# One transformer-like block pair: gathered tokens arrive already split into high and low part

## The chip, the core and the metric

The kernel runs on one core of one Trainium2 chip. The metric is the device time of one execution in microseconds, and lower is better.

## The reference

Two layers run one after the other on x (4 x 512 tokens of 128 numbers, float32). Each layer normalises x, and adds to x an attention-like part and a mixture-of-experts part of the normalised rows. The change touches layer 0's experts, of which each token uses two of eight:

```
xn = _layernorm(x, axis=-1)
x  = x + attn0(xn) + ffn0(xn)        # layer 0
# ffn0: N = 2048 tokens, E = 8 experts, TOP_K = 2, F = 352
top_logits, idx = top_k(logits, 2);  scores = softmax(top_logits)
h1 = x_rep @ w1[e].T;  a, g = split(h1, 2)
he = silu(a) * g @ w2[e].T           # for the tokens whose expert is e
out = sum over the two chosen experts of scores * he
```

Layer 1 (a state-space scan and 64 small experts) follows in the same program and is not touched.

## The kernel before

**Precision.** A product that has to keep float32 precision is done with numbers split in two: hi is the value rounded to the short multiply format, lo is the rest. Three matmuls (hi by hi, hi by lo, lo by hi) then give one product.

**Front, up to about 90 us.** VectorE writes the normalised rows into `rows` (L844, 128 partitions by 16 tiles by 128). TensorE turns them, and all queries, keys, gates and routing come from them. Meanwhile the eight experts' weights are loaded by SyncE (`load_expert`), turned on TensorE (`turn_expert`, L1254, L1258), copied by ScalarE (`copy_expert`, L605 to L610) and split by GpSimd (`split`, L476 and L477, one pair for each expert, then `e_split`). After expert 3's load SyncE waits for `rows` and writes them to DRAM as `normed` (L418). ScalarE writes the turned rms-normalised rows `xr_hi` (L634) after `copy_expert(4)`, and VectorE `xr_lo` (L912). VectorE ranks the tokens by expert, and a table `token` says which 128 tokens each of NTILE = 39 tiles holds, padded so that a tile has one expert.

**Tile loop, about 90 to 225 us.** Every engine runs its own program with its own order over the same iteration number n, from -2 to 41. In iteration n:

- TensorE: `turn_x(n+2)` transposes a gathered tile into the one bank X_BANK (L1322); `hidden(n)` reads the tile's expert number into a register and does six matmuls (L1333, L1336, L1339); `turn_hidden(n-2)` does three transposes (L1349); `output(n-3)` does three matmuls of a float32 pair each (L1360, six records).
- ScalarE: `tile_silu(n-1)`, `copy_x(n+2)` (L696), `copy_hidden(n-2)` (L710), `weigh_out(n-3)` (L719, writes `t_out`), and parts of layer 0's attention. Iteration 14 also has the block of angles (`ANGLES_AT`).
- VectorE: `gate(n-1)` (L1084), `split_x(n+2)` (L1076), and most of layer 0's attention, four blocks begun at iterations 0, 9, 19 and 28.
- GpSimd: it does not follow n. First it issues `AHEAD` = 10 gathers `fetch(0)` to `fetch(9)` (L496). Then, for each tile n, `send(n)` waits for `t_out` of tile n and scatters it to DRAM (L508), and `fetch(n + AHEAD)` follows in the same program.

`turn_x(n)` waits for tile n's gather and for `xt_lo` of tile n-1, since both halves are read out of X_BANK. Gathered tiles lie in a ring of `XRING` = 12. After the loop the two contributions of each token are read back, and layer 1 begins.

The lines of GpSimd's loop, from which the order above comes:

```
for n in range(AHEAD):
    fetch(n)
...
for n in range(NTILE):
    send(n)
    if n + AHEAD < NTILE:
        fetch(n + AHEAD)
```

Of the kernel before, what the change touches and what calls it, by code (L numbers as in the profile page):

```python
# [13 lines left out]
P = 128  # L14
# [24 lines left out]
def program(nc, x, wq, wk, wv, wa, wg, wo, rms_scale, wqkv, w1, w2, A_log, B_mat, C_mat, D_vec, W_dt, b_dt,  # L39
# [25 lines left out]
    NTILE = NTOK * TOPK // P + E0 - 1  # L65
    XRING, ORING, TRING, AHEAD = 12, 4, 3, 10
    NSEL = TOPK * NT
# [8 lines left out]

    normed = nc.dram_tensor("normed", (NTOK, D), F32).ap()
    parts = nc.dram_tensor("parts", (NTOK * TOPK + NTILE * P, D), F32).ap()

    with ExitStack() as ctx:  # L80
# [3 lines left out]
        def sem(name):  # L84
            return ctx.enter_context(nc.semaphore(name))
# [46 lines left out]
        loaded = over(base, nc.sbuf_base)  # L132
        x_tile = [loaded(f"x_tile_{r}", [P, D]) for r in range(XRING)]
        base = here()
        xn_hi = sb("xn_hi", [P, NTOK], F32R)
        xn_lo = sb("xn_lo", [P, NTOK], F32R)
        in_tiles = over(base, nc.sbuf_base)
        xt_hi = [in_tiles(f"xt_hi_{r}", [P, P], F32R) for r in range(TRING)]
        xt_lo = [in_tiles(f"xt_lo_{r}", [P, P], F32R) for r in range(TRING)]
        t_sil = [in_tiles(f"t_sil_{r}", [P, F]) for r in range(2)]  # L140
# [5 lines left out]
        xr_hi = sb("xr_hi", [P, NTOK], F32R)  # L146
        xr_lo = sb("xr_lo", [P, NTOK], F32R)
        both = over(base, nc.sbuf_base)("both", [P, NT, TOPK, P])
        turning = over(base, nc.sbuf_base)
# [119 lines left out]
        x_tile_in = [sem(f"x_tile_in{r}") for r in range(XRING)]  # L269
        x_turned, x_hi_ready, x_lo_ready = sem("x_turned"), sem("x_hi_ready"), sem("x_lo_ready")  # L270
        h0_made, sil_ready, gated, h_turned = sem("h0_made"), sem("sil_ready"), sem("gated"), sem("h_turned")
# [99 lines left out]
        def _(sp):  # L371
# [41 lines left out]
            for e in range(2, E0):  # L413
                sp.wait_ge(e_turned, 2 * (e - 2) + 2)
                load_expert(e, e % 2)
                if e == 3:
                    sp.wait_ge(tok_ready, NT)
                    sp.dma_start(normed.rearrange("(c p) d -> p c d", p=P), rows[:, :, :]).then_inc(normed_out, 16)  # L418
            sp.dma_start(rout_raw[:, :], router_w).then_inc(late_in, 16)
# [33 lines left out]
        def _(pool):  # L453
# [26 lines left out]
            split(proj_raw[:, :, :], proj_hi[:, :, :], proj_lo[:, :, :])  # L480
            pool.nop().then_inc(weights_split, 1)
            for e in range(E0):
                pool.wait_ge(e_copied, 2 * e + 1)
                split(e_t[e % 2][:, :], w_hi[:, e, :], w_lo[:, e, :])
                pool.nop().then_inc(e_split, 1)
# [6 lines left out]
            def fetch(n):  # L492

                if n >= XRING:
                    pool.wait_ge(x_turned, n - XRING + 1)
                pool.indirect_dma_start(  # L496
                    out=x_tile[n % XRING][:, :], out_offset=None, in_=normed,
                    in_offset=bass.IndirectOffsetOnAxis(ap=token[:, n:n + 1], axis=0)).then_inc(x_tile_in[n % XRING], 16)
# [85 lines left out]
        def _(act):  # L584
# [45 lines left out]
            act.activation(rsm[:, 1, :, :], rsm[:, 1, :, :], ACT.Exp).then_inc(r0_exp, 1)  # L630
            copy_expert(4)
            for b in range(NBLK):
                act.wait_ge(turned, NBLK + b + 1)
# [57 lines left out]
            def copy_x(n):  # L691

                act.wait_ge(x_turned, n + 1)
                if n >= TRING:
                    act.wait_ge(h0_made, n - TRING + 1)
                act.activation(xt_hi[n % TRING][:, :], ps[X_BANK][:, 0:P], ACT.Copy).then_inc(x_hi_ready, 1)  # L696

# [120 lines left out]
        def _(dve):  # L818
# [253 lines left out]

            def split_x(n):

                dve.wait_ge(x_hi_ready, n + 1)
                dve.tensor_tensor(xt_lo[n % TRING][:, :], ps[X_BANK][:, 0:P], xt_hi[n % TRING][:, :].bitcast(F32),  # L1076
                                  ALU.subtract).then_inc(x_lo_ready, 1)

            def gate(n):
# [8 lines left out]
            for n in range(-2, NTILE + 2):  # L1088
                if 0 <= n - 1 < NTILE:
                    gate(n - 1)  # L1090
                if n + 2 < NTILE:
                    split_x(n + 2)
                for name, b in FR_BESIDE.get(n, ()):
# [136 lines left out]
        def _(pe):  # L1230
# [86 lines left out]
            def turn_x(n):  # L1317

                pe.wait_ge(x_tile_in[n % XRING], 16 * (n // XRING + 1))
                if n >= 1:  # L1320
                    pe.wait_ge(x_lo_ready, n)
                pe.transpose(ps[X_BANK][:, 0:P], x_tile[n % XRING][:, 0:D], ident[:, :]).then_inc(x_turned, 1)  # L1322

            def hidden(n):

                e = expert_of(n)
                pe.wait_ge(x_lo_ready, n + 1)
                if n >= 2:
# [3 lines left out]
                for c in range(2):  # L1332
                    pe.matmul(acc[c], xt_hi[n % TRING][:, :], w_hi[:, e, half[c]].rearrange("p a f -> p (a f)"),  # L1333
                              start=True, stop=False)
                for c in range(2):
                    pe.matmul(acc[c], xt_hi[n % TRING][:, :], w_lo[:, e, half[c]].rearrange("p a f -> p (a f)"),  # L1336
                              start=False, stop=False)
                for c in range(2):
                    ins = pe.matmul(acc[c], xt_lo[n % TRING][:, :], w_hi[:, e, half[c]].rearrange("p a f -> p (a f)"),  # L1339
                                    start=False, stop=True)  # L1340
# [191 lines left out]
```

## Time and profile before

| | |
|---|---|
| median of 3 runs | 465.62 us (464.61 to 467.44) |
| the profiled execution's own time | 465.31 us |
| its span, first to last instruction | 463.5 us |
| TensorE busy | 340.7 us (74%) |
| VectorE busy | 348.2 us (75%) |
| ScalarE busy | 260.6 us (56%) |
| GpSimd busy | 244.0 us (53%) |
| mean granted TensorE clock | 0.884 |

The span is the time from the first instruction to the last. The execution's own time is 1.8 us longer. Busy shares are averages over the whole span, in which the front, the tile loop and layer 1 have different limits.

### The profile page before, as it was taken

Reading aid. Unit: us, or ns where it says so; the run is one execution under the profiler, and the core shown is the slowest. Engines: PE = TensorE matmul, PEld = TensorE weight load, DVE = VectorE, ACT = ScalarE, POOL = GpSimd, SP = SyncE. Lnnn points to the kernel's source line nnn. Section 1 sums busy time; section 2 is a strip of 40 time slices with the busy share of each in tenths; the row PEclk is TensorE's granted clock in tenths of the full one; section 3 lists DMA queues with packets and bytes.
Section 4 is the critical chain, followed back from the end, with each engine's and each line's share of the span. In section 5 each row is a group of like instructions: output and inputs, shape, how many; then the busy total and the mean of one; then the engine's idle time right before and its main releaser. Section 6 shows DMA issues by size and latency. Waiting matters only on the chain.

```text
span 463.5 us, 5776 instructions
## 1 busy us (share of the span) xinstructions
PE 340.7 (74%) x1491; PEld 243.5 (53%) x1491; DVE 348.2 (75%) x619; ACT 260.6 (56%) x436; POOL 244.0 (53%) x254
## 2 busy tenths in 40 slices
PE   0846879758885987979207919969797797797883
PEld 0536659437775876868104514536455454454442
DVE  5779998887984878846198775938678688688674
ACT  1477663556467356474406584384764865865820
POOL 3465400613773676853750066016497787787750
PEclk9987685958998899999757965997999999999997
DMA  6375100100111113120420000005757757668574
GB/s 173 93 201 140 28 0 2 40 17 20 45 46 30 36 46 86 47 41 23 131 87 0 0 0 2 0 0 114 136 115 136 147 113 149 130 121 158 115 151 110
DMA packets 36212, 35.09 MB, mean 76 GB/s; under 512 B 12165, under 2 KB 30838, under 8 KB 36182
## 3 DMA queue, kind: packets, MB, share of 16 engines
q0 software_dynamic: 7104, 21.90, 23.2%
q1 hardware_dynamic: 29078, 12.84, 10.3%
q8 instruction: 14, 0.23, 0.2%
q14 instruction: 16, 0.13, 0.1%
HBM read 13.29 MB, written 4.65 MB: 39 GB/s over the span
## 4 chain that ended last, share of the span: by engine, by line
PE 34%; DVE 22%; POOL 20%; issue 12%; ACT 7%; DMA 3%; DVEq 0%; SPq 0%; POOLq 0%; ACTq 0%
POOL state L561 10%; PE psum L1360 6%; POOL xn_tok L565 4%; PE psum L1333 4%; POOL g_hi L574 3%; PE psum L1373 3%; PE psum L1349 3%; PE psum L1339 2%; PE psum L1336 2%; PE psum L292 2%; PE psum L1427 2%; DVE res L1103 2%; PE psum L294 2%; PE psum L293 2%; DVE rows L844 1%
## 5 line engine op out<-in xcount | busy, mean ns | idle before, releaser
L1196 DVE TENSOR_TENSOR_SCAN state<-dec,win_t 128x1024 f32<-128x1024 f32 x32 | 73.4, 2293 | 20.8 <-ACT dec L794 20.8
L561 POOL TENSOR_SCALAR state<-state,ssm_cb 128x1024 f32<-128x1024 f32 x32 | 50.0, 1562 | 47.9 <-DVE state L1196 45.1
L803 ACT ACTIVATE sil<-psum,vec_t 128x512 f32<-128x512 f32 x64 | 43.2, 688 | 47.6 <-PE psum L294 37.1
L508 POOL DMA_INDIRECT parts<-t_out,part x39 | 40.6, 1041 | 47.5 <-ACT t_out L719 41.4
L1482 PE MATMUL psum<-hid,g_w 128*128 128x512 f32 x128 | 61.6, 595 | 0.0
L1205 DVE TENSOR_TENSOR hid<-sil,psum 128x512 f32<-128x512 f32 x64 | 41.8, 677 | 14.4 <-ACT sil L803 12.5
L292 PE MATMUL psum<-xn_hi,g_hi 128*128 128x512 f32 x64 | 39.7, 621 | 15.6 <-ACT sil L803 15.6
L496 POOL DMA_INDIRECT x_tile<-normed,token x39 | 42.8, 1096 | 13.2 <-issue 11.3
L1084 DVE TENSOR_TENSOR t_hid<-t_sil,psum 128x352 f32<-128x352 f32 x39 | 20.3, 521 | 27.5 <-ACT t_sil L703 23.5
L710 ACT ACTIVATE t_hid_t<-psum 128x384 f32<-128x384 f32 x39 | 19.2, 492 | 37.2 <-PE psum L1349 37.2
L1360 PE MATMUL psum<-w_out,t_hid_t 128*128 x234 | 36.2, 292 | 1.3 <-ACT t_out L719 1.0
L565 POOL DMA_DIRECT2D xn_tok<-state x32 | 28.7, 896 | 10.1 <-POOL state L561 9.8
L1474 PE MATMUL psum<-cw_hl,sel_now 128*128 128x512 f32 x64 | 26.6, 416 | 8.7 <-DVE hid L1205 8.7
L1333 PE MATMUL psum<-w_hi,xt_hi 128*128 x78 | 24.7, 400 | 11.1 <-issue 11.0
L1360 PEld LDWEIGHTS psum<-w_out,t_hid_t 128*128 128x128 f32 x234 | 30.2, 197 | 4.2 <-issue 2.5
L1482 PEld LDWEIGHTS psum<-hid,g_w 128*128 128x128 f32 x128 | 24.5, 191 | 15.0 <-issue 11.5
L794 ACT ACTIVATE dec<-dt_t,ssm_a 128x2044 f32<-128x2044 f32 x16 | 31.1, 1992 | 0.1
L292 PEld LDWEIGHTS psum<-xn_hi,g_hi 128*128 128x128 f32 x64 | 12.4, 195 | 30.8 <-ACT sil L803 23.9
L293 PE MATMUL psum<-xn_hi,g_lo 128*128 128x512 f32 x64 | 26.0, 406 | 0.0
L294 PE MATMUL psum<-xn_lo,g_hi 128*128 128x512 f32 x64 | 25.8, 404 | 0.0
L1240 PE MATMUL psum<-ident,xn_tok 128*128 128x128 f32 x32 | 6.7, 383 | 23.0 <-DVE xn_tok L1116 23.0
L1322 PE MATMUL psum<-ident,x_tile 128*128 128x128 f32 x39 | 11.7, 300 | 15.4 <-DVE xt_lo L1076 14.0
(308 smaller groups left out, 884.1 us busy)
## 6 DMA issues: line engine op xcount, KB each, us to landing
xn_tok<-state POOLq DMA_DIRECT2D x32, 512.0 KB, 4.5
e_raw<-in_L_ffn_w SPq DMA_DIRECT2D x16, 128.0 KB, 2.2
both<-parts SPq DMA_DIRECT2D x4, 512.0 KB, 5.4
e_raw<-in_L_ffn_w SPq DMA_DIRECT2D x8, 176.0 KB, 2.6
res<-in_L_attn_x SPq DMA_DIRECT2D x4, 256.0 KB, 3.9
normed<-rows SPq DMA_DIRECT2D x1, 1024.0 KB, 5.3
g_raw<-in_L_ffn_w SPq DMA_DIRECT2D x16, 64.0 KB, 2.3
g_w<-in_L_ffn_w SPq DMA_DIRECT2D x16, 64.0 KB, 2.3
```

Of the source, the lines that this page charges most:

```text
L292: pe.matmul(acc, w_hi, m_hi, start=True, stop=False)
L293: pe.matmul(acc, w_lo, m_hi, start=False, stop=False)
L496: pool.indirect_dma_start(out=x_tile[n % XRING][:, :], out_offset=None, in_=normed, in_offset=bass.IndirectOffsetOnAxis(ap=token[:, n:n + ...
L508: pool.indirect_dma_start(out=parts, out_offset=bass.IndirectOffsetOnAxis(ap=part[:, n:n + 1], axis=0), in_=t_out[n % ORING][:, :], in_off ...
L561: own(pool.tensor_scalar(state[k][:, :], state[k][:, :], ssm_cb[:, i * GPI + k // 2:i * GPI + k // 2 + 1], 0.0, ALU.mult, ALU.add))
L565: pool.dma_start(y_t[:, (k % 2) * HALF:(k % 2 + 1) * HALF], state[k][:, :], accum_op=ALU.add).then_inc(y_in[k], 16)
L803: act.activation(sil[:, c % 2, :], ps[c % 2][:, :], ACT.Silu, bias=vec_t[:, V_B1 + c // NBLK:V_B1 + c // NBLK + 1]).then_inc(h_silu, 1)
L1196: dve.tensor_tensor_scan(state[k][:, :], dec[n % DECS][:, at_half], win_t[:, at_half], 0.0, ALU.mult, ALU.add).then_inc(scanned, 1)
L1205: dve.tensor_tensor(hid_ring[c % HRING], sil[:, c % 2, :], ps[2 + c % 2][:, :], ALU.mult).then_inc(hid_done, 1)
L1333: pe.matmul(acc[c], xt_hi[n % TRING][:, :], w_hi[:, e, half[c]].rearrange("p a f -> p (a f)"), start=True, stop=False)
L1360: ins = pe.matmul(ps[O_BANK][:, 0:P], t_hid_t[n % 2][:, c * P:(c + 1) * P], w_out[:, e, c, :].rearrange("p a d -> p (a d)"), start=(c == 0 ...
L1482: pe.matmul(ps[4 + tb][:, :], g_w2[g % GPI][:, :], hid_ring[c % HRING], start=False, stop=g == NG - 1, skip_group_check=True).then_inc(g_o ...
```

## The change

The normalised rows are split once, on GpSimd, after the split of the projection weights and before the first expert's split. `rows_hl` holds for each row 128 high and then 128 low numbers; it lies in the memory of `xr_hi` and `xr_lo`, so ScalarE waits for the write to DRAM before it writes `xr_hi`. SyncE writes `rows_hl` to `normed`, now 1 KB a row. A gather brings 1 KB a token, TensorE transposes the high and the low half side by side in X_BANK, ScalarE copies both at once (256 columns), and VectorE's `split_x` goes. The ring of gathered tiles goes from 12 to 8 (of twice the size) and `AHEAD` from 10 to 7.

```diff
-    XRING, ORING, TRING, AHEAD = 12, 4, 3, 10
+    XRING, ORING, TRING, AHEAD = 8, 4, 3, 7
-    normed = nc.dram_tensor("normed", (NTOK, D), F32).ap()
+    normed = nc.dram_tensor("normed", (NTOK, 2 * D), F32).ap()
-        x_tile = [loaded(f"x_tile_{r}", [P, D]) for r in range(XRING)]
+        x_tile = [loaded(f"x_tile_{r}", [P, 2, D]) for r in range(XRING)]
+        rows_hl = over(base, nc.sbuf_base)("rows_hl", [P, NT, 2, D], F32R)
@@ sync, after the load of expert 3
-                    sp.wait_ge(tok_ready, NT)
-                    sp.dma_start(normed.rearrange("(c p) d -> p c d", p=P), rows[:, :, :]).then_inc(normed_out, 16)
+                    sp.wait_ge(rows_split, 1)
+                    sp.dma_start(normed.rearrange("(c p) d -> p c d", p=P),
+                                 rows_hl[:, :, :, :].rearrange("p c h d -> p c (h d)").bitcast(F32)
+                                 ).then_inc(normed_out, 16)
@@ gpsimd, between the projections' split and the experts'
+            pool.wait_ge(tok_ready, NT)
+            split(rows[:, :, :], rows_hl[:, :, 0, :], rows_hl[:, :, 1, :])
+            pool.nop().then_inc(rows_split, 1)
@@ scalar, before xr_hi
+            act.wait_ge(normed_out, 16)
@@ scalar, copy_x(n)
-                act.activation(xt_hi[n % TRING][:, :], ps[X_BANK][:, 0:P], ACT.Copy).then_inc(x_hi_ready, 1)
+                act.activation(xt[n % TRING][:, :, :].rearrange("p h d -> p (h d)"), ps[X_BANK][:, 0:2 * P], ACT.Copy).then_inc(x_copied, 1)
@@ vector
-            def split_x(n):
-                dve.wait_ge(x_hi_ready, n + 1)
-                dve.tensor_tensor(xt_lo[n % TRING][:, :], ps[X_BANK][:, 0:P], xt_hi[n % TRING][:, :].bitcast(F32),
-                                  ALU.subtract).then_inc(x_lo_ready, 1)
@@ tensor, turn_x(n) and hidden(n)
-                    pe.wait_ge(x_lo_ready, n)
-                pe.transpose(ps[X_BANK][:, 0:P], x_tile[n % XRING][:, 0:D], ident[:, :]).then_inc(x_turned, 1)
+                    pe.wait_ge(x_copied, n)
+                pe.transpose(ps[X_BANK][:, 0:P], x_tile[n % XRING][:, 0, :], ident[:, :])
+                pe.transpose(ps[X_BANK][:, P:2 * P], x_tile[n % XRING][:, 1, :], ident[:, :]).then_inc(x_turned, 1)
-                pe.wait_ge(x_lo_ready, n + 1)
+                pe.wait_ge(x_copied, n + 1)
```

## Rows read from the trace of the kernel before

**Rows 1.** Waits from 90 to 226 us: us in total, times, longest us.
```profile
PE psum L1322 <- DVE xt_lo L1076: 14.0, 8, 4.5
```
**Rows 2.** TensorE's timeline: start us, us, engine, line, operation [idle before <-releaser].
```profile
102.92 0.45 PE L1322 MATMUL psum<-ident,x_tile 128*128 128x128 f32 x1 [1.59 <-DVE xt_lo L1076]
103.80 0.95 PE L1333 MATMUL psum<-w_hi,xt_hi 128*128 x2 [0.43 <-issue]
...
112.74 0.30 PE L1322 MATMUL psum<-ident,x_tile 128*128 128x128 f32 x1 [0.99 <-DVE xt_lo L1076]
...
135.14 0.27 PE L1322 MATMUL psum<-ident,x_tile 128*128 128x128 f32 x1
...
150.42 0.30 PE L1322 MATMUL psum<-ident,x_tile 128*128 128x128 f32 x1 [4.54 <-DVE xt_lo L1076]
...
168.56 0.27 PE L1322 MATMUL psum<-ident,x_tile 128*128 128x128 f32 x1
...
210.17 0.27 PE L1322 MATMUL psum<-ident,x_tile 128*128 128x128 f32 x1
```
**Rows 3.** ScalarE's timeline: the weighing of tiles 0, 2, 13 and 19.
```profile
108.98 0.37 ACT L719 ACTIVATE t_out<-psum,weight 128x128 f32<-128x128 f32 x1 [0.38 <-PE psum L1360]
...
116.04 0.37 ACT L719 ACTIVATE t_out<-psum,weight 128x128 f32<-128x128 f32 x1 [0.30 <-PE psum L1360]
...
155.01 0.37 ACT L719 ACTIVATE t_out<-psum,weight 128x128 f32<-128x128 f32 x1 [0.42 <-PE psum L1360]
...
171.43 0.37 ACT L719 ACTIVATE t_out<-psum,weight 128x128 f32<-128x128 f32 x1 [0.26 <-PE psum L1360]
```
**Rows 4.** GpSimd's timeline: the first send and the gather after it.
```profile
109.63 1.01 POOL L508 DMA_INDIRECT parts<-t_out,part  x1 [14.36 <-ACT t_out L719]
110.94 0.98 POOL L496 DMA_INDIRECT x_tile<-normed,token  x1 [0.30 <-issue]
```
**Rows 5.** DMA issues: count, KB each, median us from the issue's start to landing.
```profile
normed<-rows SPq DMA_DIRECT2D x1, 1024.0 KB, 5.3
g_raw<-in_L_ffn_w SPq DMA_DIRECT2D x16, 64.0 KB, 2.3
...
x_tile<-normed,token POOLq DMA_INDIRECT x39, 2.6
...
sw_raw<-in_L_ffn_sw SPq DMA_DIRECT2D x1, 256.0 KB, 3.3
```
**Rows 6.** Chain of waits, one light tile: start us, us, what.
```profile
180.58 0.33 PE psum L1349 x3
```
**Rows 7.** Groups by line: count | busy us, mean ns | idle before us.
```profile
L710 ACT ACTIVATE t_hid_t<-psum 128x384 f32<-128x384 f32 x39 | 19.2, 492 | 37.2 <-PE psum L1349 37.2
L477 POOL TENSOR_TENSOR w_lo<-e_t,w_hi 128x704 fp32r<-128x704 f32 x8 | 14.4, 1804 | 0.7
L1076 DVE TENSOR_TENSOR xt_lo<-psum,xt_hi 128x128 fp32r<-128x128 f32 x39 | 11.1, 285 | 1.8 <-ACT xt_hi L696 1.8
L476 POOL TENSOR_SCALAR w_hi<-e_t 128x704 fp32r<-128x704 f32 x8 | 7.1, 890 | 15.3 <-ACTq L606 15.1 <-POOL w_lo L477 0.2
```
**Rows 8.** Timelines of the front, 10 to 41 us: VectorE, SyncE's queue, TensorE, ScalarE.
```profile
10.87 6.21 DVE L844 TENSOR_SCALAR rows<-res,mv,nrm 128x128 f32<-128x128 f32 x16 [0.15 <-DVE nrm L841]
...
27.98 0.43 SPq L418 DMA_DIRECT2D normed<-rows  x1
...
35.35 1.43 PE L1254 MATMUL psum<-ident,e_raw 128*128 128x128 f32 x6 [3.87 <-DMA e_raw<-in_L_ffn_w]
...
27.86 0.76 ACT L605 ACTIVATE e_t<-psum 128x704 f32<-128x704 f32 x1 [1.03 <-PE psum L1254]
...
40.90 2.42 ACT L634 ACTIVATE xr_hi<-psum,vec_t 128x512 fp32r<-128x512 f32 x4
```
**Rows 9.** Two stretches of the loop: engines' busy us, PEclk, DMA share, GB/s.
```profile
92.00:104.00 12.00, 5.86 (x17) 4.24 (x18) 10.59 (x20) 7.01 (x13) 2.66 (x3) 0.54 0.10 22
112.00:126.00 14.00, 11.37 (x73) 9.91 (x74) 13.36 (x23) 7.89 (x22) 9.26 (x9) 1.00 0.13 38
```

More of the change, by code:

```diff
@@ L137, in program @@
         in_tiles = over(base, nc.sbuf_base)
-        xt_hi = [in_tiles(f"xt_hi_{r}", [P, P], F32R) for r in range(TRING)]
-        xt_lo = [in_tiles(f"xt_lo_{r}", [P, P], F32R) for r in range(TRING)]
+        xt = [in_tiles(f"xt_{r}", [P, 2, P], F32R) for r in range(TRING)]
+        xt_hi, xt_lo = [t[:, 0, :] for t in xt], [t[:, 1, :] for t in xt]
         t_sil = [in_tiles(f"t_sil_{r}", [P, F]) for r in range(2)]
@@ L269, in program @@
         x_tile_in = [sem(f"x_tile_in{r}") for r in range(XRING)]
-        x_turned, x_hi_ready, x_lo_ready = sem("x_turned"), sem("x_hi_ready"), sem("x_lo_ready")
+        x_turned, x_copied, rows_split = sem("x_turned"), sem("x_copied"), sem("rows_split")
         h0_made, sil_ready, gated, h_turned = sem("h0_made"), sem("sil_ready"), sem("gated"), sem("h_turned")
@@ L496, in fetch @@
                 pool.indirect_dma_start(
-                    out=x_tile[n % XRING][:, :], out_offset=None, in_=normed,
+                    out=x_tile[n % XRING][:, :, :].rearrange("p h d -> p (h d)"), out_offset=None, in_=normed,
                     in_offset=bass.IndirectOffsetOnAxis(ap=token[:, n:n + 1], axis=0)).then_inc(x_tile_in[n % XRING], 16)
@@ L1090, in _ @@
                     gate(n - 1)
-                if n + 2 < NTILE:
-                    split_x(n + 2)
                 for name, b in FR_BESIDE.get(n, ()):
@@ L1332, in hidden @@
                 for c in range(2):
-                    pe.matmul(acc[c], xt_hi[n % TRING][:, :], w_hi[:, e, half[c]].rearrange("p a f -> p (a f)"),
+                    pe.matmul(acc[c], xt_hi[n % TRING], w_hi[:, e, half[c]].rearrange("p a f -> p (a f)"),
                               start=True, stop=False)
                 for c in range(2):
-                    pe.matmul(acc[c], xt_hi[n % TRING][:, :], w_lo[:, e, half[c]].rearrange("p a f -> p (a f)"),
+                    pe.matmul(acc[c], xt_hi[n % TRING], w_lo[:, e, half[c]].rearrange("p a f -> p (a f)"),
                               start=False, stop=False)
                 for c in range(2):
-                    ins = pe.matmul(acc[c], xt_lo[n % TRING][:, :], w_hi[:, e, half[c]].rearrange("p a f -> p (a f)"),
+                    ins = pe.matmul(acc[c], xt_lo[n % TRING], w_hi[:, e, half[c]].rearrange("p a f -> p (a f)"),
                                     start=False, stop=True)
```

## The prediction

> **What bounds the kernel now.** I began with the page's head, from which the table has the span of 463.5 us; the execution's own time, 465.31, is 1.81 us more. The busy shares of the table do not say what limits the tile loop, so I went to its waits. The change removes VectorE's subtraction, and the longest wait that hangs on it is the first transpose's: 14.0 us in 8 times, 4.5 us the longest [rows 1]. Most of that is not the subtraction's own time: VectorE runs in order, and the subtraction stands behind the gate product, which waits for ScalarE, and behind attention work. Then I read TensorE's timeline, one L1322 row for each tile [rows 2]. I call T(m) the start of tile m's transpose; it opens iteration m-2. The rows shown are T(4) = 102.92, T(7) = 112.74, T(15) = 135.14, T(18) = 150.42, T(24) = 168.56 and T(38) = 210.17. From T(24) to T(38) a tile takes 41.61 / 14 = 2.97 us, and from T(7) to T(38) 97.43 / 31 = 3.14 us. TensorE works for most of that, in order, and no transpose of these waits for a gather, since ten were issued ahead.
>
> The views that decide are ScalarE's timeline [rows 3] beside GpSimd's [rows 4]. Gathers after the first ten are issued by GpSimd only behind a send, and a send waits for `t_out`. Before, tile m+10's gather stood behind tile m's send: output(m) ends iteration m+3, and tile m+10 is turned at the start of iteration m+8, so four whole iterations, some 12 us, lay between. The change makes the lead 7: tile m+7 is turned at the start of iteration m+5, one iteration after output(m). About 3 us are left for a path that takes longer.
>
> **That path, step by step.** Let T(j) be the start of an iteration whose transpose had to wait.
>
> 1. From T(j) to the weighing of the tile that this iteration puts out: 116.04 - 112.74 = 3.30 us, in an iteration whose transpose waited [rows 2, 3]. Where it did not wait, it is 171.43 - 168.56 = 2.87 us. I take 3.30, as the transposes would now wait.
> 2. The second transpose. Three transposes take 0.33 us [rows 6], so one adds 0.11 us; it could hide in the gap after it (0), or cost the whole 0.27 us of a single one [rows 2]. I take 0.11, the rate of transposes in a row.
> 3. Weighing and wake-up of GpSimd: 109.63 - 108.98 = 0.65 us [rows 3, 4].
> 4. The send ahead of the gather: 110.94 - 109.63 = 1.31 us [rows 4].
> 5. The gather, from its issue to landing: 2.6 us now, at 64 KB [rows 5]. It will bring 128 KB. Lower bound of the addition: 0. Upper: from a 64 KB load to a 256 KB one it is 1.0 us more, so 0.33 for each 64 KB [rows 5]. I take 0.1, nearer to none, because the number of rows fetched stays at 128 and most of 2.6 us is there at 64 KB already.
> 6. Landing to transpose: 0.1, an estimate, as no such wait is in the trace; GpSimd's wake-up within step 3 is 109.63 - 108.98 - 0.37 = 0.28 us [rows 3, 4], and it could be so much here (2.3 us over the 13 periods below).
>
> The sum is P = 3.41 + 0.65 + 1.31 + 2.7 + 0.1 = 8.17 us, and it is the time from T(j) to T(j+2): the gather of tile j+2 stands behind the send of tile j-5, which comes out in the iteration that T(j) opens. Two iterations thus take 8.17 us, and 6.3 before. GpSimd itself, two sends and two gathers of 1.3 us each in that time, is not full.
>
> In step 5 a rule can be weighed against the row. The Trainium skill, page "DMA: Bandwidth & Descriptors", section "Anatomy of one DMA", says that a DMA from GpSimd costs about 2.0 us, nearly all of it completion, plus its bytes at 436 GB/s. By that the addition is an estimated 0.15 us instead of 0.1, and over the 13 periods below the time would be 0.65 us more.
>
> **The loop summed.** Start: VectorE is the limit before T(4). Its three subtractions ahead of the first gate go, and the first no longer holds the engine until ScalarE's copy; that is 0.5 us of waiting and 0.2 of work. The transpose at 102.92 waits no more, and TensorE's matmuls of 103.80 [rows 2] can start when the gate is out, which I put at 102.0: 1.8 us gained. The first send is then at 107.83, and T(7) = 107.83 + 1.31 + 2.7 + 0.1 = 111.94. To T(15) there are four periods, 32.68, giving 144.62. From T(15) to T(18) the kernel already takes 15.28 us [rows 2], with a long block of ScalarE's angles, more than the gathers ask for; I keep it: 159.90. From T(18) the next even tile follows the weighing of tile 13, 4.59 us behind T(18) [rows 2, 3], with steps 2 to 6: 4.59 + 0.11 + 0.65 + 1.31 + 2.7 + 0.1 = 9.46, so T(20) = 169.36. To T(38) there are nine periods, 73.53: T(38) = 242.89. It was 210.17 [rows 2]. The loss is 32.7 us, with the start's gain inside it. After T(38) nothing is gathered, and the rest of the loop and layer 1 keep their length.
>
> **The other edits.**
>
> - VectorE's 39 subtractions, 11.1 us [rows 7]: gone, worth the 1.8 us at the start. Later they lie beside the wait for gathers.
> - ScalarE's copy of 256 columns instead of 128: under the 492 ns that 384 columns take [rows 7]. It reads the tile of two iterations on and is not among steps 1 to 6. I cost it at nothing; if gathers came in time, the copy would still have over 1 us before the next transpose asks for the bank.
> - GpSimd's split of 2048 columns, by 704 columns at 890 and 1804 ns [rows 7]: 2.6 + 5.2 = 7.8 us from 17.1, when the rows are done [rows 8], to 25. Queued behind it are the eight expert splits. The first is then out at 27.8, and ScalarE copies expert 2 at 27.86, for which it needs just that. Cost 0; if VectorE slows GpSimd, up to 1 us.
> - SyncE waits for the split only at 27.98 [rows 8], 3 us later than it is there. Cost 0.
> - The write of 2 MB instead of 1 MB, which took 5.3 us [rows 5]: between the same and 10.6 us. ScalarE's new wait asks for it at 40.90 [rows 8], and it lands by 38.6. But the load of expert 4, queued behind it, was already waited for until 35.35 [rows 8], and may come up to 5.3 us later. Between it and the ranking on VectorE lie `xr_hi`, the next experts and the projections; they have some 3 us of slack. I take 0, and keep the other 2.3 us, with the 1 us of the split, as 3 us for the upper end.
>
> **Time.** 465.31 + 32.7 = 498.0 us, against its own execution; the median of the three runs is 0.3 us above it. Forecast 498.
>
> **Range.** With 2.87 in step 1, nothing for the second transpose and nothing for the bytes, P is 7.53 and the loop loses 13 x 0.64 = 8.3 us less: 490. With 0.27 and 0.33, P is 8.56: 5 more, with the front's 3 it is 506. This holds the forecast's own cases; I widen it to 486 to 510 for ScalarE's and VectorE's attention work, whose place against the waits will shift.
>
> **Rivals.**
>
> - **The gathers come in time.** It holds if path 3 to 6 (4.8 us) fits between output(m) and T(m+7), which needs a tile to take more than about 4.8 us by itself. For it: from T(15) to T(18) it is 5.1 us. Against it: 2.97 us in light stretches. Then the start's 1.8 us, and about 0.4 us at each of four later waits for the subtraction, are gained, and 39 x 0.11 = 4.3 us at most are lost: between 462 and 466, so 464. Chance 0.05. This is the case that does not end slower.
> - **TensorE's clock falls in the gaps.** From 92 to 104 us, with waits of over 2 us, the granted clock is 0.54, near the lower of the two levels, and from 112 to 126 us, with a wait of 0.99 us inside, 1.00 [rows 9, 2]. After the idle 4.54 us, step 1 took 4.59 instead of 3.30 us [rows 2, 3]. The gaps I expect are 8.17 - 3.41 - 2.98 = 1.8 us for each two tiles, nearer to the 0.99. If it fell, P would be 1.3 longer: 13 x 1.3 = 17 us, 515. Chance 0.08. The Trainium skill, page "TensorE: Matmul & The Clock Gate", section "HAM oscillation — how this bites in real kernels", tells of this in a kernel whose stretches of matmuls were shorter than each wait for data; here the stretches would be longer than the waits.
> - **The front gives way.** The doubled write delays the experts by its full 5.3 us, and 3 us of slack leave 2.3: 500. Chance 0.09.
>
> That the change doesn't do what it says I see no way to: each step is issued as written.
>
> **Chances.** Forecast 0.78, the front 0.09, the clock 0.08, gathers in time 0.05. A difference of 1% is about what can be told from none, as the three runs spread over 0.6%. Faster by over 1% (under 461) is the far end of the first rival, 0.01; within 1% is the rest of it, 0.04; slower 0.95.
>
> **What would show it.** Right: L1322 waits for the DMA of `x_tile` in about every second tile or more, some 1.8 us for each two; T(m+2) - T(m) is near 8.2 us and T(38) near 243; a send starts 0.65 us after each weighing, while it lagged before. The gather lands in 2.6 to 2.9 us. L1076 is absent and the first L1333 matmul on tile 2 is near 102. The granted clock from 112 us on stays at 1.00. Wrong: no wait on `x_tile`, or a distance of two tiles below 7 us, which would put steps 3 to 6 in doubt; matmuls that take twice as long, which would show the clock; `xr_lo` ending later than 47 us, which would show the front.

## The result, and the profile after

The changed kernel takes **511.36 us** (median of 10 runs, 507.65 to 517.26), against 465.39 us for the kernel before in the same session (10 runs, 464.06 to 467.44). The ratio is 1.0983, with an interval of 1.094 to 1.1025. The profiled execution took 513.09 us, and its span is 510.8 us. The forecast was 498, with 510 as the upper end, so the direction was right and the time lies 1.4 us outside the range.

The page of the changed kernel: the head, the granted clock in 40 slices, the start of the chain, and four groups (count, busy us, mean ns, idle before):

```profile
span 510.8 us, 5818 instructions
...
PEclk9976775897988888888787589589899999999997
...
PE 26%; POOL 23%; DVE 19%; DMA 14%; issue 10%; ACT 5%; SPq 2%; DVEq 0%; POOLq 0%; ACTq 0%
...
L514 POOL DMA_INDIRECT parts<-t_out,part x39 | 38.6, 990 | 96.0 <-ACT t_out L726 94.2
...
L502 POOL DMA_INDIRECT x_tile<-normed,token x39 | 42.0, 1078 | 13.2 <-issue 11.3
...
L703 ACT ACTIVATE xt<-psum 128x256 fp32r<-128x256 f32 x39 | 15.0, 383 | 24.8 <-PE psum L1322 24.6
...
L1321 PE MATMUL psum<-ident,x_tile 128*128 128x128 f32 x39 | 13.1, 335 | 42.6 <-DMA x_tile<-normed,token 38.1
```

Two things are to be seen. The first transpose (L1321, which was L1322) now waits 38.1 us in all for the gather, where before it waited 14.0 us for the subtraction [rows 1]. And the clock row, which the prediction left at full speed once the loop runs, stands at 8 and 7 from slice 12 to slice 21, the larger part of the loop. From 140 to 200 us the granted clock is 0.86; in the kernel before it was 0.94 there.

TensorE's timeline shows what a wait does. First transposes of tiles 9, 10, 11 and 13 with the matmuls behind two of them (start us, us, then idle before and who ended it):

```profile
122.88 0.33 PE L1321 MATMUL psum<-ident,x_tile 128*128 128x128 f32 x1 [1.94 <-DMA x_tile<-normed,token]
...
125.57 1.48 PE L1360 MATMUL psum<-w_out,t_hid_t 128*128 x6
126.85 0.42 PE L1321 MATMUL psum<-ident,x_tile 128*128 128x128 f32 x1
...
131.82 0.33 PE L1321 MATMUL psum<-ident,x_tile 128*128 128x128 f32 x1 [2.05 <-DMA x_tile<-normed,token]
...
134.30 0.93 PE L1360 MATMUL psum<-w_out,t_hid_t 128*128 x6
...
139.99 0.33 PE L1321 MATMUL psum<-ident,x_tile 128*128 128x128 f32 x1 [1.69 <-DMA x_tile<-normed,token]
```

From tile 11 to tile 13 it is 8.17 us, the forecast's period to the hundredth. From tile 9 to tile 11 it is 8.94. The six output matmuls took 0.93 us in the period of 8.17 and 1.48 in that of 8.94. Stretches cut around them show what goes with it (last three columns: granted clock, DMA share, GB/s):

```profile
120.00:124.00 4.00, 1.65 (x11) 1.23 (x10) 3.46 (x5) 1.59 (x4) 3.04 (x3) 1.00 0.23 66
124.00:127.00 3.00, 3.00 (x16) 2.93 (x16) 0.17 (x1) 0.49 (x1) 0.22 (x1) 0.61 0.15 44
...
132.00:136.00 4.00, 3.46 (x26) 3.01 (x26) 1.42 (x2) 1.59 (x4) 0.80 (x2) 1.00 0.18 53
...
142.00:145.00 3.00, 3.00 (x15) 2.93 (x14) 0.00 (x0) 1.14 (x4) 0.01 (x1) 0.50 0.12 36
```

After the gap of 1.94 us, at 122.88, the granted clock fell to 0.61 from 124 to 127 us, after that of 1.69 us, at 139.99, to 0.50 from 142 to 145, the lower level. After the one of 2.05 us between them it did not fall. So the length of the gap alone does not say whether the clock falls. It falls late, too, in these two cases about 1.8 us after the matmuls have begun again, and they then run at 1.2 GHz for a while.

GpSimd's side of one period, the sends of tiles 2 and 3 with the gathers of tiles 9 and 10 behind them:

```profile
118.77 0.99 POOL L514 DMA_INDIRECT parts<-t_out,part  x1 [3.49 <-ACT t_out L726]
120.06 0.97 POOL L502 DMA_INDIRECT x_tile<-normed,token  x1 [0.30 <-issue]
121.62 0.99 POOL L514 DMA_INDIRECT parts<-t_out,part  x1 [0.59 <-ACT t_out L726]
122.92 1.30 POOL L502 DMA_INDIRECT x_tile<-normed,token  x1 [0.30 <-issue]
```

The gather issued at 120.06 is what the transpose at 122.88 waited for; it comes 2.82 us after the issue. The next, issued at 122.92, was there at 126.85. So of each two tiles only one waits, as the forecast's period of two tiles has it: from tile 7 to tile 35 the fifteen odd ones wait for the gather, 1.67 to 3.12 us each, and no even one does.

The whole of it, in starts of tiles' first transposes (us):

| | before | forecast | after |
|---|---|---|---|
| T(0) | 91.41 | 91.41 | 93.74 |
| T(7) | 112.74 | 111.94 | 113.42 |
| T(15) | 135.14 | 144.62 | 149.14 |
| T(18) | 150.42 | 159.90 | 162.48 |
| T(20) | 156.88 | 169.36 | 172.49 |
| T(38) | 210.17 | 242.89 | 257.11 |
| rest of the execution | 255.14 | 255.1 | 255.98 |

### The profile page after: what moved, and what is told of

Read it like the earlier page. It is cut to its first block, busy times and chain, and to the rows that moved or that the text cites. A ratio compares the mean times of both kernels' runs of the same rounds, so it can differ in the third digit from the quotient of the medians.

```text
span 510.8 us, 5818 instructions
## 1 busy us (share of the span) xinstructions
PE 358.0 (70%) x1530; PEld 261.6 (51%) x1530; DVE 343.9 (67%) x580; ACT 266.6 (52%) x436; POOL 250.4 (49%) x256
## 4 chain that ended last, share of the span: by engine, by line
PE 26%; POOL 23%; DVE 19%; DMA 14%; issue 10%; ACT 5%; SPq 2%; DVEq 0%; POOLq 0%; ACTq 0%
POOL state L567 10%; DMA x_tile<-normed,token 10%; PE psum L1360 4%; POOL xn_tok L571 4%; POOL g_hi L580 3%; POOL parts L514 3%; PE psum L1333 3%; PE psum L1373 3%; PE psum L1349 2%; PE psum L1339 2%; PE psum L1427 2%; DVE res L1102 2%; PE psum L1336 2%; ACT t_out L726 1%; POOL g_lo L581 1%
## 5 line engine op out<-in xcount | busy, mean ns | idle before, releaser
L514 POOL DMA_INDIRECT parts<-t_out,part x39 | 38.6, 990 | 96.0 <-ACT t_out L726 94.2
L567 POOL TENSOR_SCALAR state<-state,ssm_cb 128x1024 f32<-128x1024 f32 x32 | 52.1, 1628 | 44.1 <-DVE state L1195 40.8
L1321 PE MATMUL psum<-ident,x_tile 128*128 128x128 f32 x39 | 13.1, 335 | 42.6 <-DMA x_tile<-normed,token 38.1
L1360 PE MATMUL psum<-w_out,t_hid_t 128*128 x234 | 40.7, 321 | 1.5 <-ACT t_out L726 1.1
L1360 PEld LDWEIGHTS psum<-w_out,t_hid_t 128*128 128x128 f32 x234 | 36.7, 234 | 3.2 <-issue 2.5
L1333 PE MATMUL psum<-w_hi,xt 128*128 x78 | 27.1, 435 | 10.3 <-ACT xt L703 6.0
L1321 PEld LDWEIGHTS psum<-ident,x_tile 128*128 128x128 f32 x39 | 6.3, 161 | 46.9 <-DMA x_tile<-normed,token 41.6
L703 ACT ACTIVATE xt<-psum 128x256 fp32r<-128x256 f32 x39 | 15.0, 383 | 24.8 <-PE psum L1322 24.6
```

Source lines behind the costliest of these rows:

```text
L514: pool.indirect_dma_start(out=parts, out_offset=bass.IndirectOffsetOnAxis(ap=part[:, n:n + 1], axis=0), in_=t_out[n % ORING][:, :], in_off ...
L567: own(pool.tensor_scalar(state[k][:, :], state[k][:, :], ssm_cb[:, i * GPI + k // 2:i * GPI + k // 2 + 1], 0.0, ALU.mult, ALU.add))
L1333: pe.matmul(acc[c], xt_hi[n % TRING], w_hi[:, e, half[c]].rearrange("p a f -> p (a f)"), start=True, stop=False)
L1360: ins = pe.matmul(ps[O_BANK][:, 0:P], t_hid_t[n % 2][:, c * P:(c + 1) * P], w_out[:, e, c, :].rearrange("p a d -> p (a d)"), start=(c == 0 ...
```

## Experiments

The theory that I set out from after the result: the loop is bound by the round from a weighing by way of send and gather to the transpose, because the lead is 7, and its period is longer than forecast because the clock falls in the gaps. Its rivals: the doubled rows are the cost (gather, write), the front's delay is the cost, or the second transpose and the wider copy are.

### The change with the old lead: e1_lead10

Everything of the change stays, and the lead is 10 with a ring of 12. The four more places lie in the memory of `rows`, which nothing reads by then.

```diff
-    XRING, ORING, TRING, AHEAD = 8, 4, 3, 7
+    XRING, ORING, TRING, AHEAD = 12, 4, 3, 10
...
-        x_tile = [loaded(f"x_tile_{r}", [P, 2, D]) for r in range(XRING)]
+        x_tile = [loaded(f"x_tile_{r}", [P, 2, D]) for r in range(8)]
...
+        more = over(base, nc.sbuf_base)
+        x_tile += [more(f"x_tile_{r}", [P, 2, D]) for r in range(8, XRING)]
```

> The changed kernel with the old lead: AHEAD = 10 and XRING = 12, the four extra ring places laid over the memory of the dead `rows`. Everything else of the change stays (split in the front, 1 KB gathers, two transposes, wide copy, no subtraction). Theory 1, the lead alone makes the loss, since a gather issued behind the send of seven tiles earlier comes too late: no wait on x_tile, time 463 to 469 us (the start of the loop 2.3 us late from the front, up to 2 us gained where the subtraction held the first matmuls). Rival, the doubled work of each tile (second transpose, 1 KB rows, 256-column copy) makes it: time stays near 511 us.

It took 458.72 us, ratio 0.9881 [0.9846, 0.9916]. No transpose waits for a gather any more. Of the first transpose's waits, from 90 to 222 us (us in total, times, longest), the largest that another engine ends is

```profile
PE psum L1323 <- ACT xt L705: 9.3, 7, 3.8
```

From T(24) to T(25) it is 2.66 us, as it is in light stretches before, so the second transpose costs nothing that can be seen. The granted clock is 0.97 from 140 to 200 us, where it was 0.86. The rest of the change thus makes the kernel 1.2% faster, and the lead of 7 costs it 52.6 us. Doubled rows, second transpose and wider copy are out as the cause of the loss.

### One step of the lead: e2_lead8

```diff
-    XRING, ORING, TRING, AHEAD = 8, 4, 3, 7
+    XRING, ORING, TRING, AHEAD = 8, 4, 3, 8
```

> The changed kernel with AHEAD = 8 and its ring of 8. Tile m+8's gather then has three iterations from T(m+5) on: the path of 3.4 + 4.8 = 8.2 us over three iterations is 2.7 us for each, under the 2.97 that a tile takes by itself. Theory 1: little is left of the loss, 466 to 474 us, with a few waits on x_tile after iterations of 2.6 us. A theory by which the loss grows evenly with each missing tile of lead (46 us for three) says 496 us.

464.84 us, ratio 1.0003 [0.9978, 1.0028]. TensorE waits for a gather once, 0.3 us. One tile more of lead, with the ring as it is in the change, brings back the whole loss against the kernel before. It is not as good as a lead of 10 (0.9881, the intervals lie apart). From tile 8 on, gathers are issued 2.8 to 8.8 us ahead of their transposes, most under 4.4, against 7.9 us and more in e1, so little is left in hand. Which waits make the 6 us is not shown: the profiled execution, at 461.12 us, is the fastest of the ten.

### The kernel before with the short lead: e3_before_lead7

```diff
-    XRING, ORING, TRING, AHEAD = 12, 4, 3, 10
+    XRING, ORING, TRING, AHEAD = 12, 4, 3, 7
```

> The kernel before with AHEAD = 7 and nothing else changed (ring 12, 512-byte rows, one transpose, the subtraction in place). Theory 1: the whole loop loss is here too, T(j+2) - T(j) about 9 us, time 500 to 511 us; the front stays as before, so some 2 us under the changed kernel. Rival, the doubled work: 465 us.

506.45 us, ratio 1.0898 [1.086, 1.0937]. The lead alone, with 512-byte rows, one transpose and the subtraction in place, gives nine tenths of the loss. From T(7) to T(37) there are 15 periods in 135.97 us, 9.06 each, against 138.08 us and 9.20 in the changed kernel. Where the transpose waits undisturbed, it follows the gather's issue by 2.6 us here and by 2.8 us there: that is the price of 128 KB instead of 64 KB, 0.2 us. What the rest of the change is worth depends on the lead: with a lead of 10 it makes the kernel faster (458.72 in e1 against 464.23 before), with a lead of 7 slower (511.36 against 506.45 here). Of those 4.9 us, 2.7 are there at T(0) (93.74 against 91.07), and 3.5 at T(38) (257.11 against 253.59).

### The gaps filled: e4_filled

TensorE does seven matmuls on constants (14 records) into the bank of the transposes ahead of the wait for the gather of each odd tile from 7 on. They are not part of the computation; what they write is overwritten.

```diff
             def turn_x(n):
+                if n >= 1:
+                    pe.wait_ge(x_copied, n)
+                if n >= 7 and n % 2 == 1:
+                    for _ in range(7):
+                        pe.matmul(ps[X_BANK][:, 0:P], ident[:, :], ones[:, 0:P], start=True, stop=True)
                 pe.wait_ge(x_tile_in[n % XRING], 16 * (n // XRING + 1))
```

> The changed kernel, with seven matmuls of 128 columns (into the transposes' bank, overwritten after) put on TensorE ahead of the wait for each odd tile from 7 on, about 1.6 us of work inside gaps of 2 to 3 us; it adds work that the output does not need. Theory 2, step 1 takes 4.15 instead of 3.3 us on average because the granted clock falls in the gaps: with the gaps partly filled step 1 of odd tiles falls to about 3.4 us, T(j+2) - T(j) to 8.5, time to about 500 us, mean granted clock up. Rival, step 1 is longer for another reason (register reads, waits on ScalarE): the time stays at 511 us or rises.

505.73 us, ratio 1.0909 [1.0855, 1.0962]: more work on TensorE, and a median 5.6 us lower. The changed kernel's interval, [1.094, 1.1025], overlaps this one a little, so by the times alone the gain is likely and not certain. TensorE's timeline around tiles 11 and 13:

```profile
130.17 1.73 PE L1322 MATMUL psum<-ones,ident 128*128 128x128 f32 x14
131.73 0.27 PE L1324 MATMUL psum<-ident,x_tile 128*128 128x128 f32 x1
...
138.31 1.73 PE L1322 MATMUL psum<-ones,ident 128*128 128x128 f32 x14
139.87 0.27 PE L1324 MATMUL psum<-ident,x_tile 128*128 128x128 f32 x1
```

The filler reaches to the transpose, and the period is 8.14 us. A window of this kernel (granted clock third from the end):

```profile
140.00:200.00 60.00, 48.32 (x342) 42.74 (x341) 32.31 (x48) 33.23 (x72) 28.97 (x29) 1.00 0.19 56
```

The clock is at 1.00 instead of 0.86 there, and step 1 of the prediction takes 2.38 to 3.33 us in 14 of 15 periods, 3.06 in the mean of all 15, where it was 4.15. Not all of the 1.09 us is the clock, since the transposes here follow on running work. And the run is no clean removal: the filler often runs on after a gather has landed, so that from the gather's issue to the transpose it is 3.76 us in the mean instead of 3.11. The 15 periods from T(7) to T(37) take 131.49 us instead of 138.08 in the two profiled executions, of which this kernel's is its fastest and the changed kernel's is above its median. That the clock no longer falls when the gaps are filled is shown. That a fall costs time is seen in the changed kernel's own trace: step 1 is 3.32 us in the mean of the four periods without a fall and 4.46 in that of the eleven with one, which makes an estimated 11 x 1.14 = 12.5 us. How much of it a kernel without falls would get back this run does not settle. The agreement of 8.14 with the forecast's 8.17 is chance, of a shorter step 1 and a longer step 5.

### The front alone: e5_front_only

The kernel before, with the front of the change: GpSimd's two passes over the rows, the write of 2 MB and ScalarE's wait. The high place holds the exact rows and the low place zeros; a gather brings 512 bytes from the even rows, and the loop is untouched. One operation of VectorE on 39 columns doubles the row numbers.

```diff
...
+            own(pool.tensor_scalar(rows_hl[:, :, 0, :], rows[:, :, :], 1.0, 0.0, ALU.mult, ALU.add))
+            own(pool.tensor_tensor(rows_hl[:, :, 1, :], rows[:, :, :], rows_hl[:, :, 0, :], ALU.subtract))
+            pool.nop().then_inc(rows_split, 1)
...
+            act.wait_ge(normed_out, 16)
```

> The kernel before with the change's front alone: GpSimd's two operations on 2048 columns, SyncE's wait for them, the 2 MB write and ScalarE's wait for it. The high place holds the exact rows (the low place then holds zeros), and the gathers still bring 512 bytes, from rows at even numbers of a table of twice the length, which takes one more tiny operation on VectorE (0.2 us). The tile loop is untouched. Theory, the front costs what the trace of the changed kernel shows, the first tile turned 2.3 us later: 1.5 to 3 us more than before (466 to 467). Rival, the front is hidden as I forecast: no difference.

469.5 us beside 465.24 for the kernel before, ratio 1.0096 [1.0062, 1.0131]. T(0) is at 95.85. The front, which I had put at nothing, costs about 4.3 us in this kernel. In the changed one T(0) is 2.3 us late and here 4.4; why it is more here stays open. Single executions of kernels with one and the same front differ here: T(0) is 93.74 in the changed kernel, 94.08 in e1, 93.11 in e2.

### The subtraction given back as idle work: e6_dummy_sub

The kernel of e1, with one subtraction of constants by VectorE in each iteration, which nothing reads.

```diff
+                    dve.wait_ge(x_copied, n + 3)
...
+                    dve.tensor_tensor(scr[:, :], ones[:, 0:P], ones[:, 0:P], ALU.subtract).then_inc(scr_done, 1)
```

> The changed kernel with the old lead (e1), and VectorE has again a subtraction of 128 columns in each iteration, in the old place behind the gate and behind ScalarE's copy, but of constants into a tile that nobody reads, so nobody waits for it. Theory 3, what e1 gained over before (458.7 against 464.2) came from TensorE and the next transposes no longer standing behind VectorE's queue: then this stays within 1.5 us of e1, 458 to 460. Rival, it came from VectorE's 11 us of work being gone: then it goes back by most of 5.5 us, 462 to 464.

462.33 us, ratio 0.994 [0.9919, 0.9961]; its operations took 285 ns each, as long as the subtraction did [rows 7]. From T(0) to T(38) it is 118.76 us before, 110.40 in e1 and 113.25 here. The result lies between the two explanations: in these profiled executions 2.9 of e1's 8.4 us in the loop go with VectorE's work, and 5.5 stay when the work is there and nobody waits for it. By the ratios, 0.9881 and 0.994, half of e1's gain in time stays.

### The split moved: e7_moved

The kernel of e1, with the split of the rows between experts 3 and 4, in other memory, and the write behind the last expert's load. VectorE waits for the write before `slot_hot`.

```diff
             for e in range(E0):
+                if e == 4:
+                    pool.wait_ge(tok_ready, NT)
+                    pool.wait_ge(qkv_t_made, NBLK)
+                    split(rows[:, :, :], rows_hl[:, :, 0, :], rows_hl[:, :, 1, :])
...
```

> e1 with the split of the rows moved: GpSimd does it between the splits of experts 3 and 4, where it stood idle 4 to 6 us, and `rows_hl` lies over xn_hi and xn_lo, so ScalarE's wait goes; SyncE writes it after expert 7's load, so no expert's load stands behind 2 MB; VectorE waits for the write before slot_hot. Theory: the 2.3 us of the front come back, 455 to 457 us. Rival, the front's 2.3 us is not the write but something else that GpSimd's work does to VectorE: then 458 to 460.

460.59 us, ratio 0.99 [0.9871, 0.9929], not better than e1. VectorE's timeline shows what the new place costs:

```profile
36.83 1.56 DVE L895 TENSOR_TENSOR rsm<-rsm 128x128 f32<-128x128 f32 x1
38.43 1.19 DVE L899 MAX8 rsm<-rsm 128x8 f32<-128x8 f32 x16
39.65 3.33 DVE L902 TENSOR_TENSOR rsm<-rsm 128x128 f32<-128x128 f32 x1
```

The two operations on 128 x 128 numbers, a product and a subtraction, took 0.29 us each in the kernel before. This is the second of them there:

```profile
38.33 0.29 DVE L893 TENSOR_TENSOR rsm<-rsm 128x128 f32<-128x128 f32 x1
```

In e7 GpSimd's two passes ran from 36.36 to 38.26 and from 38.34 to 42.83, and each of the two operations ends 0.1 to 0.2 us after the pass beside it. VectorE is held for the whole rest of GpSimd's instruction, 4.3 us in the two cases together. That this is all of what e7 loses again is not shown.

### The gather ahead of the send: e8_lead8_first

The kernel of e2, with GpSimd's two steps exchanged.

```diff
-                send(n)
                 if n + AHEAD < NTILE:
                     fetch(n + AHEAD)
+                send(n)
```

> The changed kernel with AHEAD = 8, its ring of 8, and in GpSimd's loop the gather of tile n+8 issued ahead of the send of tile n (behind the send of n-1), so it has 1.3 us less ahead of it and one iteration more. Theory 1: no wait on x_tile is left, and the time is e1's, 458 to 460 us, without the extra memory (e2, with the send first, 464.8). Rival: the sends now come later and ScalarE waits for free output places: slower than e2.

460.78 us, ratio 0.9895 [0.9864, 0.9925]. Gathers are now issued 5 to 7 us ahead of their transposes (T(9) to T(13)), and a lead of 8 is worth nearly as much as one of 10.

### The write late: e9_late_write, and e1 once more: e10_lead10_again

The kernel of e1, with `rows_hl` in memory that is free longer and the write behind the last expert's load; ScalarE waits for it before its first write over that memory. e10 is e1's kernel in the same session.

```diff
-                if e == 3:
-                    sp.wait_ge(rows_split, 1)
-                    sp.dma_start(normed..., rows_hl...).then_inc(normed_out, 16)
+            sp.wait_ge(rows_split, 1)
+            sp.dma_start(normed..., rows_hl...).then_inc(normed_out, 16)
             sp.dma_start(rout_raw[:, :], router_w).then_inc(late_in, 16)
```

> e1 (the change with the old lead) with the write of `rows_hl` moved behind the load of expert 7. GpSimd's split stays where the change put it, at 17 us, beside an idle stretch of VectorE; `rows_hl` lies over memory of the at_all and for_front tiles, and ScalarE waits for the write before the first square into for_front (near 55 us). Theory 4, the front's cost comes from expert 4's load standing behind the 2 MB write: VectorE reaches slot_hot near 62 to 63 us as before (e1: 65.8), and the time is 455 to 457 us, 2.5 to 3.5 us under e1. Rival, the cost comes from GpSimd's two long operations themselves: no gain over e1.

> The kernel of e1 once more, beside e9 on the same chip: the measure for it. Ratio to before as in e1, 0.988 within its interval.

459.15 us, ratio 0.9865 [0.9843, 0.9886], beside 459.02 us, 0.9872 [0.9847, 0.9897]. T(0) is at 94.11 and 93.81. That the doubled write alone delays the front is not borne out. It does delay expert 4, whose transposes wait 7.37 us for the load in e10 and for no load in e9; but taking that away moved nothing.

### The split behind VectorE's small operations: e11_split_behind, e12_both

e7's rows sent me back to VectorE beside the split where the change has it. In e1 and in e9, GpSimd now waits for VectorE's small operations first:

```diff
             pool.wait_ge(tok_ready, NT)
+            pool.wait_ge(small_copied, 1)
             split(rows[:, :, :], rows_hl[:, :, 0, :], rows_hl[:, :, 1, :])
```

> The kernel of e1 (lead of ten, ring of twelve), with one wait added: GpSimd begins the split of the rows only when VectorE has made its small operations ahead of the blocks (turn_lo, sb_sum). Theory A, the front's delay begins with VectorE: the sum of two columns sb_sum takes 1.54 us beside the split and 0.16 us where the split lies elsewhere, and TensorE's first expert and the projections stand behind it. Then sb_sum is at 0.16 us again, the projections' copy qkv is back at 24.6 us (24.51 in the kernel before, 25.6 to 26.9 with the split there), and, as the experts' loads stay as late as in e1, about half of the front's delay is gone: 457.5 us. Theory B, it is the load of expert 4 behind the doubled write: qkv comes earlier, but the first transpose of the tile loop stays at 93.8 to 94.1 us, and the time at 459.

> The kernel of e9 (e1 with the write of the rows behind the last expert's load) with the same added wait of GpSimd as in e11. If the front's delay has two causes, the held VectorE and the load behind the doubled write, each hiding the other, this is the only run in which both are gone: expert 4 is turned near 33.6 us, slot_hot starts near 62 us as in the kernel before, the tile loop opens at about 91.5 us, and the time is 456. If neither is the cause, it is 459 as e1, e9 and e10 were; if the first alone is, it equals e11.

e11 took 457.18 us, ratio 0.9835 [0.9811, 0.9859], and e12 457.09 us, 0.9838 [0.981, 0.9867]. The timeline of e10, without the wait (GpSimd, VectorE, TensorE):

```profile
17.12 1.90 POOL L481 TENSOR_SCALAR rows_hl<-rows 128x2048 fp32r<-128x2048 f32 x1 [1.71 <-DVE rows L853]
17.16 0.29 DVE L860 TENSOR_TENSOR turn_lo<-psum,turn_hi 128x128 fp32r<-128x128 f32 x1
17.48 1.54 DVE L862 TENSOR_TENSOR sb_sum<-vec_t 128x1 f32<-128x1 f32 x1
...
26.50 0.56 DVE L870 COPY qkv<-psum 128x384 f32<-128x384 f32 x1 [4.84 <-PE psum L1271]
...
41.62 1.43 PE L1255 MATMUL psum<-ident,e_raw 128*128 128x128 f32 x6 [7.37 <-DMA e_raw<-in_L_ffn_w]
...
65.55 4.42 DVE L973 TENSOR_TENSOR slot_hot<-lane,slot_p 128x4096 f32<-128x4096 f32 x1
...
93.81 0.30 PE L1323 MATMUL psum<-ident,x_tile 128*128 128x128 f32 x1 [1.36 <-issue]
```

and that of e12, with it and with the late write:

```profile
17.91 0.16 DVE L863 TENSOR_TENSOR sb_sum<-vec_t 128x1 f32<-128x1 f32 x1
...
25.03 0.56 DVE L871 COPY qkv<-psum 128x384 f32<-128x384 f32 x1 [4.33 <-PE psum L1272]
...
34.31 1.41 PE L1256 MATMUL psum<-ident,e_raw 128*128 128x128 f32 x6 [2.08 <-ACTq L619]
...
63.53 4.43 DVE L974 TENSOR_TENSOR slot_hot<-lane,slot_p 128x4096 f32<-128x4096 f32 x1
...
91.79 0.31 PE L1324 MATMUL psum<-ident,x_tile 128*128 128x128 f32 x1 [1.36 <-issue]
```

A sum of two columns takes 1.54 us beside GpSimd's first pass and 0.16 us ahead of it, and TensorE's first expert and the projections stand behind it. With it out of the way and the write early (e11), the projections' copy `qkv` is at 24.67, near the 24.51 of the kernel before, but expert 4 waits 7.98 us for its load, and T(0) stays at 94.16. With the write late and VectorE held (e9), T(0) is 94.11. Only with both gone (e12) does the loop open at 91.79, 0.4 us behind the kernel before. So the front's delay at T(0) had two causes, and each hid the other. This rests on one profiled execution of each kernel. Those of the five kernels with the change's front unaltered (the changed one, e1, e2, e8, e10) have T(0) between 93.11 and 94.72, so the 91.79 of e12 lies clear of them, but its size of 2.3 us is good to about 1 us.

The expected texts were half right each. For e11 the first theory had the time (457.5) and the second the start of the loop (94.16, as in e1). For e12 the loop's start came as expected, and the time of 456 did not: 2.4 us at T(0) against e11 are 1.4 us at T(38) (203.14 against 204.51), and the medians are equal. Whether e11 is faster than e1's kernel at all is open: the intervals overlap, and T(38) (204.51 against 204.48) and the last send (218.49 against 218.48) are at the same place. Both have the lowest ratios of this study, 1.6% under the kernel before.

## Why the prediction was right or wrong

The mechanism was right: the lead binds, one tile of each two waits, and each wait follows weighing, send, gather and landing. e1 and e3 show it from both sides. What failed is the price of a period, in step 1 above all, and the front that was put at nothing. The profiled execution took 513.09 us against 498.0, 15.1 us more: 14.2 of them are there by T(38), and 0.8 come after it. Point by point, over the 15 periods from T(7) to T(37), 9.20 us each:

- **Step 1, transpose to weighing: mis-sized, and most of the miss.** With the second transpose it was put at 3.41 us and measured 4.15, the mean over 15 periods. It has two values rather than one: 3.21 to 3.45 us in four periods, and 4.03 to 4.71 in the other eleven, and in exactly these eleven the clock fell. 15 x 0.74 = 11.1 us. The price of a fall was in the prediction, 1.3 us, from the row behind 4.54 us of idle; it measured 1.1 (4.46 less 3.32). What failed is that the sum has no fall in it and the rival that has them got 0.08, because a gap of 1.8 us seemed nearer to the 0.99 us after which the clock stayed up. Falls came after gaps of 1.7 to 3.1 us, while the four periods without one had gaps of 2.05 to 2.63 us. The trace of the kernel before already spoke against that reading. There the clock fell behind a gap hardly longer than 0.99 us (the start of tile 16, and a window behind it; granted clock third from the end):

```profile
139.10 0.30 PE L1322 MATMUL psum<-ident,x_tile 128*128 128x128 f32 x1 [1.07 <-DVE xt_lo L1076]
...
141.00:144.00 3.00, 3.00 (x15) 2.92 (x14) 2.35 (x5) 1.08 (x3) 1.00 (x1) 0.50 0.19 49
```

So the sign that the clock stays at 1.00 from 112 us on did not hold for the kernel before either. That rival's 515 is nearer to the result than the forecast. The Trainium skill, page "TensorE: Matmul & The Clock Gate", section "HAM oscillation — how this bites in real kernels", tells of a clock that falls again and again where a kernel waits for DMA and of a loss at each return. The trace agrees in that, with eleven falls in 15 periods; that here the stretches of matmuls are longer than the waits, which I had counted against it, did not prevent them.
- **Step 2, second transpose:** put at 0.11; e1's light tile of 2.66 us, with two transposes, is as short as one before, so nothing of it is seen there.
- **Steps 3 and 4, send and the way to it:** put at 0.65 and 1.31, measured 0.64 and 1.30. Right.
- **Steps 5 and 6, landing to transpose:** put at 2.8 us together and measured 3.11, the mean. Its lowest values are 2.75 to 2.86, so the term is right for an undisturbed gather; the mean lies above it since some gathers took 3.2 to 4.0. Of the term, 0.1 us was for the doubled bytes; beside e3 they measured 0.2. In part GpSimd's own instruction was longer: 1.66 us instead of 0.97 at 183.74, while VectorE did attention work. Why the others took longer is open. 15 x 0.3 = 4.6 us.
- **The angles:** T(15) to T(18) was kept at 15.28 us and took 13.34, so 1.9 us came back. The forecast let the angles interrupt the period and had even tiles wait from T(20) on. It was not interrupted: T(17) and T(19) waited for their gathers as well, 2.94 and 3.12 us, and the odd tiles went on waiting up to tile 35.
- **The start:** I gave it 1.8 us of gain. From T(0) to the first send it is 15.55 us instead of 18.22, a gain of 2.7, but T(0) is 2.3 us later: the gain is there, and the front took most of it. The first send is at 109.29 instead of the forecast 107.83.
- **The front, at nothing: wrong.** T(0) is 2.3 us later, and e5 shows 4.3 us of time. I had looked at where GpSimd's split ends, and not at whom it holds while it runs; and behind expert 4, whose transposes now wait 8.12 us for the load instead of 3.87 [rows 8], I had counted on 3 us of slack. By e12 both have to go for the 2.3 us to come back; there the first send is at 107.39. The front is why T(7) is 1.5 us later than forecast.
- **The range.** It was built on the bounds of the terms and the front, with the clock's 515 outside. (Its two ends also leave out the step from T(18) to T(20), which is worth 0.2 us at the lower and 0.4 at the upper.) With that rival at its proper weight the upper end would have been past 515.

By which of these the 15.1 us came: T(7) 1.5, T(7) to T(15) 3.0, the angles -1.9, T(18) to T(20) 0.6, T(20) to T(38) 11.1, the rest 0.8.

## What to carry to other kernels

A prefetch lead is counted from the instruction that allows the next fetch, not from its number: here 7 means one iteration of cover, 8 two, and the step between them was worth 46 us. When a wait enters a loop of matmuls, price each period at the lower clock too, and look for every fall of the granted clock in the trace at hand before giving it a chance: one gap that left the clock up proves little, as here it fell behind 1.07 us and stayed behind 2.63. Before work is given to GpSimd, look at what VectorE does beside it with two inputs from SBUF, and at what is queued behind the transfer that follows.

## What the runs showed of the hardware

- The granted clock fell after gaps of 1.7 to 3.1 us in 11 of 15 periods, though TensorE was busy for 69% of the time from 108 to 250 us, and did so 0.3 to 2.2 us after the matmuls had begun again. In the four other periods, with gaps of 2.05, 2.20, 2.63 and 2.37 us, it stayed at 1.00. With seven small matmuls in each gap it was 1.00 from 140 to 200 us, instead of 0.86.
- In the rows of e7 and e10 a VectorE instruction whose two inputs are in SBUF is held for all that is left of GpSimd's pass over the rows: 0.16 us became 1.54, 0.29 became 3.33. The `turn_lo` subtraction with one input in PSUM, which ran just ahead of the first of these beside the same pass, kept its 0.29 us. The Trainium skill, page "GPSIMD Engine Reference", section "8. Key points", says that GpSimd shares its SBUF interfaces with VectorE and contends with VectorE instructions that have two SBUF inputs; the rows agree, and the small operation waited out all the rest of the long one.
- Doubling a gather's rows from 512 bytes to 1 KB made it 0.2 us longer, and doubling the 1 MB write made it 8.4 us instead of 5.3.
